# A context turned by 32x32 blocks on VectorE, probability copies on two engines, and a new static order, in a gated cross-attention model on eight cores

## The diff under test

- The last flow unit and the cross-attention of layer 1 (TURNED) skip `otc`, `otT` and `ctxT`. A step `otn` on VectorE turns the 128x256 context out of PSUM by 32x32 blocks, takes the reciprocals, multiplies all 256 columns, and turns back by blocks. Its projection is two matmuls with weights whose rows are laid out with zero rows between heads; the bias of the last flow unit's context goes into `fa` as one more matmul.
- Eight of the copies of cross-attention probabilities in layer 0 go from ScalarE to VectorE (`st` in BY_DVE), and five more score tiles of layer 0 go the way of X_BY_ACT.
- TensorE's waits for the banks, the experts' weights and the small weights move from the head of the experts to ahead of the last turn, `('xT', 'M', 0)`.
- Some modelled durations and arrival times change, and TURNS, LIFT and the seed are new; so the order of nearly all steps on all engines is new.
- Small weights of the late stages share one tile with two helpers of the biases, and are loaded only after the helpers were used.

```diff
-X_BY_ACT = [(0, 0, 0), (0, 0, 1), (0, 0, 3), (0, 1, 0), (0, 1, 2), (0, 2, 1), (0, 3, 0), (0, 3, 1), (1, 0, 0), (1, 0, 1)]
+X_BY_ACT = [(0, 0, 0), (0, 0, 2), (0, 0, 3), (0, 1, 0), (0, 1, 1), (0, 2, 0), (0, 2, 1), (0, 2, 2), (0, 2, 3), (0, 3, 0), (0, 3, 1), (0, 3, 2), (0, 3, 3), (1, 0, 0), (1, 0, 1)]
+TURNED = [('F', 5, 0), ('X', 1, 0)]
...
-                work['st', kind, c, t, g, 0] = [pe(1070), act(512)]
+                work['st', kind, c, t, g, 0] = [pe(1070), by(('st', kind, c, t, g, 0), 512)]
...
+        if (kind, c, t) in TURNED:
+            work['otn', kind, c, t] = [('DVE', 1.45, 1.50)]
+            return
...
-        work['load_f', c] = [('SP', .9, .9), dma(1.25, 2.9)]
+        work['load_f', c] = [('SP', .9, .9), dma(1.25, 4.6)]
...
-        return [('st', 'F', 0, 1, 0, 0)]
+        return [('st', 'F', 0, 1, 0, 0)] + [('prepT',)] * bool(TOGETHER)
...
-          ... ('prep', 0): 12.0, ('prepb', 0): 12.0, ('xv', 1): 12.0, ('kb', 'X', 1, -1): 12.0}
+          ... ('bz',): 8.6, ('prep', 0): 14.5, ('prepb', 0): 14.5, ('xv', 1): 17.0, ('kb', 'X', 1, -1): 17.0}
...
+        TOT, TON = (KRS[:, 256 * n:256 * n + 256] for n in range(2))
+        CTH = KX[:, 0:256].rearrange("p (a t) -> p a t", a=2)
...
                 elif k == 'xT':
                     ln = ('ln',) + s_[1:]
+                    if s_[1] == 'M':
+                        for uses in bank_uses:
+                            if uses[-1] != s_:
+                                W(*bank_left(uses[-1]))
+                        pe.wait_ge(sems['load_m'], 16 * 5)
+                        pe.wait_ge(sems['moe_in'], total['moe_in'])
...
+                    if ('X', L, t) in TURNED:
+                        W('context_ready', ('otn', 'X', L, t))
+                        for a in range(2):
+                            last = pe.matmul(bank[:, 0:P], CTH[:, a, :], XWO1[:, a, :], start=(a == 0), stop=(a == 1))
...
                 elif k == 'fin':
-                    pe.matmul(bank[:, 0:P], CTXT[nth[ct] % 2][:], WO[:, NN - 1, :], start=False, stop=True).then_inc(sems['fin_written'], 1)
+                    W('context_ready', ('otn', 'F', NN - 1, 0))
+                    for a in range(2):
+                        last = pe.matmul(bank[:, 0:P], CTH[:, a, :], WO5[:, a, :], start=False, stop=(a == 1))
...
             def pe_moe():
-                for uses in bank_uses:
-                    W(*bank_left(uses[-1]))
-                pe.wait_ge(sems['load_m'], 16 * 5)
-                pe.wait_ge(sems['moe_in'], total['moe_in'])
+                W(read(('xT', 'M', 0)), ('xT', 'M', 0))
...
+                elif k == 'st':
+                    W('st_written', s_)
+                    if pt_nth[s_] >= NPT:
+                        W('pv_done', pv_of(pt_order[pt_nth[s_] - NPT]))
+                    dve.tensor_copy(pt(s_)[0:SK, :, :], bank[0:SK, :].rearrange("p (a t) -> p a t", a=4)).then_inc(sems['x_moved'], 1)
...
+                elif k == 'otn':
+                    _, kind, c, t = s_
+                    H, d = HEADS[kind], DH[kind]
+                    W('pv_done', last_pv(kind, c, t))
+                    link(dve.transpose(TOT, BANK[in_bank['pv', kind, c, t, 0][0]][:, 0:2 * P]))
+                    o, to = (a.rearrange("p (h e) -> p h e", h=H) for a in (TOT, TON))
+                    link(dve.reciprocal(REC[0][:, 0:H], o[:, :, d]))
+                    link(dve.tensor_tensor(to, o, REC[0][:, 0:H].unsqueeze(2).broadcast_to([P, H, 2 * P // H]), ALU.mult))
+                    dve.transpose(CTH, TON).then_inc(sems['context_ready'], 1)
```

More of the change, by code:

```diff
@@ L45 @@
 BY_DVE = [
[3 rows of a table removed]
-    ('otc', 'F', 1, 1), ('otc', 'F', 1, 2), ('otc', 'X', 0, 0), ('otc', 'X', 0, 1), ('otc', 'X', 0, 2), ('prep', 2), ('prep', 3), ('prep', 4),
-    ('prep', 5), ('prepB',), ('qx', 'F', 1, 1, 1), ('qx', 'F', 4, 0, 0), ('qx', 'F', 5, 0, 0), ('vb', 2), ('xT', 'X0', 2), ('xq', 0, 1), ('xq', 0, 2),
-    ('xq', 1, 0),
[6 rows of a table added]
 ]
@@ L83, in max_heads, with context_of @@
     return (GM * g, GM) if (c, t) in HALVES else (0, 2 * GM)
+def context_of(*unit):
+    return ('otn' if unit in TURNED else 'ctxT',) + unit
 def query_step(kind, c, t):
@@ L191, in spread_by @@
 def spread_by(step, n):
-    return ('DVE', 0.00058 * n + 0.16, 0.00058 * n + 0.24) if step in BY_DVE else ('ACT', 0.00098 * n + 0.11, 0.00098 * n + 0.21)
+    return ('DVE', 0.00058 * n + 0.21, 0.00058 * n + 0.28) if step in BY_DVE else ('ACT', 0.00098 * n + 0.11, 0.00098 * n + 0.21)
 def pool(*ops):
@@ L224, in attention @@
                 n = max_heads(c, t, g)[1]
-                work['mp', kind, c, t, g], work['mT', kind, c, t, g] = [dve(0, 0) if c else dve(4 * n, 0, 0)], [pe(134), spread_by(('mT', kind, c, t, g), P * n)]
+                work['mp', kind, c, t, g], work['mT', kind, c, t, g] = [('DVE', .55, .50) if c else ('DVE', .78, .72)], [pe(134), spread_by(('mT', kind, c, t, g), P * n)]
             for g in range(2):
@@ L234, in norm @@
     def norm(tag, t):
-        work['ls', tag, t], work['ln', tag, t], work['xT', tag, t] = [('DVE', .61, .73), ('Pool', .63, .63)], [('DVE', .26, .28)], [pe(260), by(('xT', tag, t), 128)]
+        work['ls', tag, t], work['ln', tag, t], work['xT', tag, t] = [('DVE', .61, .73), ('Pool', .63, .63)], [('DVE', .30, .30)], [pe(260), by(('xT', tag, t), 128)]
     for L in (0, 1):
@@ L325, in needs @@
         return [('st', kind, c, t) + divmod(pvb(kind, c) * j + i, KTILES[kind]) for i in range(pvb(kind, c))] + ([('pv', kind, c, t, j - 1)] if j else [('vb', c)] if c == NN - 1 else [])
-    if k == 'otc':
+    if k in ('otc', 'otn'):
         return [last_pv(*a)]
@@ L332, in needs @@
     if k == 'wox':
-        return [('ctxT', 'X') + a, ('xb',) + a]
+        return [context_of('X', *a), ('xb',) + a]
     if k == 'wo':
@@ L369, in needs @@
     if k == 'fa':
-        return [('wo', NN - 2, 0), ('pn', NN - 1), ('gate',)]
+        return [('wo', NN - 2, 0), ('pn', NN - 1), ('gate',), biases(NN - 1)]
     if k == 'fin':
-        return [('fa',), ('ctxT', 'F', NN - 1, 0)]
+        return [('fa',), context_of('F', NN - 1, 0)]
     if k == 'gate':
@@ L395, in bank_back @@
         return ('fin',), 1
-    return (('otc',) + a[0:3], 0) if k == 'pv' and a[3] == 0 else None
+    return (('otn' if a[0:3] in TURNED else 'otc',) + a[0:3], 0) if k == 'pv' and a[3] == 0 else None
 def rings(s_, last):
@@ L432 @@
 LOADED = {('ls', 'X0', 0): 3.5, ('ls', 'X0', 1): 6.3, ('ls', 'X0', 2): 6.3, ('ls', 'X0', 3): 6.3, ('kb', 'X', 0, -1): 5.0, ('xT', 'X0', 0): 5.3, ('xv', 0): 8.4, ('tg',): 8.6, ('xb', 0, 0): 7.0,
-          ('load_f', 0): 6.7, ('load_sel', 'K'): 6.7, ('load_sel', 'Q'): 6.7, ('load_sel', 'R'): 6.7, ('prep', 0): 12.0, ('prepb', 0): 12.0, ('xv', 1): 12.0, ('kb', 'X', 1, -1): 12.0}
+          ('load_f', 0): 6.7, ('load_sel', 'K'): 6.7, ('load_sel', 'Q'): 6.7, ('load_sel', 'R'): 6.7, ('bz',): 8.6, ('prep', 0): 14.5, ('prepb', 0): 14.5, ('xv', 1): 17.0, ('kb', 'X', 1, -1): 17.0}
 TURNS = [
-    ('F', 1, 1), ('F', 5, 0), ('F', 0, 1), ('F', 1, 3), ('F', 2, 1), ('F', 1, 2), ('F', 0, 0), ('F', 2, 3), ('X', 1, 0), ('F', 0, 3), ('F', 2, 2),
-    ('F', 1, 0), ('F', 2, 0), ('F', 4, 0), ('X', 0, 3), ('F', 3, 0), ('X', 0, 2), ('X', 0, 1), ('F', 0, 2), ('X', 0, 0),
+    ('X', 0, 3), ('X', 0, 2), ('F', 0, 1), ('F', 1, 1), ('F', 5, 0), ('F', 1, 2), ('F', 0, 3), ('F', 3, 0), ('F', 1, 3), ('F', 1, 0), ('F', 0, 0),
+    ('F', 2, 1), ('X', 0, 1), ('F', 4, 0), ('X', 1, 0), ('F', 0, 2), ('F', 2, 3), ('F', 2, 0), ('F', 2, 2), ('X', 0, 0),
 ]
-UNIT_STEPS = ('qx', 'qw', 'qr', 's', 'mp', 'mT', 'st', 'pv', 'otc', 'otT', 'ctxT')
+UNIT_STEPS = ('qx', 'qw', 'qr', 's', 'mp', 'mT', 'st', 'pv', 'otc', 'otT', 'ctxT', 'otn')
 LIFT = {
[12 rows of a table removed]
-    'load_f 1': 4.6, 'load_f 2': -16.1, 'load_f 3': -10.7, 'load_f 4': 3.5, 'load_f 5': 4.3, 'load_moe': -2.0, 'load_moe ': 84.7, 'load_moe 0': -7.7,
[3 rows of a table removed]
-    'load_moe 9': 37.3, 'load_sel': 23.2, 'load_sel ': 13.9, 'load_sel K': 0.3, 'load_sel Q': -1.0, 'load_sel R': -18.4, 'load_sel_e': -26.4,
[16 rows of a table removed]
-    'prep F4': -31.8, 'prep F5': 7.0, 'prepB': -27.2, 'prepB ': 8.5, 'prepT': 2.6, 'prepT ': -32.3, 'prepb': -10.8, 'prepb 0': 46.7, 'prepb 5': 81.6,
[23 rows of a table removed]
[11 rows of a table added]
+    'load_f 1': 39.3, 'load_f 2': -2.3, 'load_f 3': 5.6, 'load_f 4': 17.8, 'load_f 5': 8.2, 'load_moe': 16.7, 'load_moe ': 153.0, 'load_moe 0': -4.0,
[3 rows of a table added]
+    'load_sel': 40.7, 'load_sel ': 7.2, 'load_sel K': 37.0, 'load_sel Q': 8.2, 'load_sel R': -4.2, 'load_sel_e': -11.6, 'load_sel_e ': 30.3,
[14 rows of a table added]
+    'prep F3': 11.3, 'prep F4': 29.8, 'prep F5': -57.5, 'prepB': 0.5, 'prepB ': 1.4, 'prepT ': 2.1, 'prepb 0': -18.2, 'prepb F0': 20.1,
[23 rows of a table added]
 }
@@ L647, in copied, with pt_made @@
     def copied(unit):
+        if unit in TURNED:
+            return 'context_ready', ('otn',) + unit
         otc = ('otc',) + unit
```

(78 more changed lines are left out.)

## The program it belongs to

```python
def cross(x, y):                       # both layers
    q, k, v = x @ wq + bq, y @ wk + bk, y @ wv + bv      # split into 16 heads of 8
    attn = softmax(q k^T / sqrt(8))
    return (attn v) @ wo + bo
def flow(inputs):                      # layer 0
    for c in range(6):
        q = ew[c, 0] * (nodes[in_q] @ We[eq] + be[eq])   # k and v alike
        o = mha(q, k, v, Wq[c], Wk[c], Wv[c], Wo[c])     # softmax over all 512 rows of the sequence
        nodes[c] = act_w[c] * o + q
    return layernorm(nodes[5]) * ln_g + ln_b
x = x + tanh(g_xattn[0]) * cross(layernorm(x), ctx)
x = x + tanh(g_ffn[0]) * flow(layernorm(x))
x = x + tanh(g_xattn[1]) * cross(layernorm(x), ctx)
x = x + tanh(g_ffn[1]) * experts(layernorm(x))           # router, top 8 of 64, shared expert
```

## Baseline

| | us |
|---|---|
| median of 3 runs | 238.77 |
| lowest, highest | 238.41, 258.13 |
| the profiled execution | 239.29 |
| span of its slowest core | 237.5 |
| spans of its eight cores | 232.8 to 237.5 |

### Its profile

One profiled execution on the slowest core, in us unless ns is written; L12 is line 12 of the kernel. 1 busy time (PEld: TensorE's weight loads), 2 busy tenths in 40 slices (PEclk: granted clock), 3 DMA queues, 4 the chain that ended last, 5 costly groups with the idle time before them and its releaser, 6 DMA issues. The chain is left out here.

```text
span 237.5 us, 7481 instructions; the slowest of 8 cores (232.8 to 237.5 us)
## 1 busy us (share of the span) xinstructions
PE 218.2 (92%) x2822; PEld 175.5 (74%) x2822; DVE 161.7 (68%) x419; ACT 132.3 (56%) x293; POOL 60.8 (26%) x107
## 2 busy tenths in 40 slices
PE   6909999999999998999989999999999889989996
PEld 5608788787888775676568765777787777779995
DVE  4712779798989659999933698998759044256472
ACT  3314798245876862973788447849576505343300
POOL 6510406984602460630510680000000020000000
PEclk9999999999999999999999999999999999999999
DMA  6799800544769567459459457700340000000000
GB/s 97 122 170 343 278 7 6 135 97 116 208 150 284 128 196 178 131 170 218 112 138 238 103 182 177 239 0 3 110 163 0 3 3 0 3 0 3 0 1 14
DMA packets 24979, 26.86 MB, mean 113 GB/s; under 512 B 13248, under 2 KB 19136, under 8 KB 24320
## 3 DMA queue, kind: packets, MB, share of 16 engines
q1 hardware_dynamic: 24832, 26.25, 42.1%
q10 hardware_dynamic: 112, 0.13, 0.2%
HBM read 20.02 MB, written 6.36 MB: 111 GB/s over the span
## 5 line engine op out<-in xcount | busy, mean ns | idle before, releaser
L1283 ACT ACTIVATE pt<-bank 128x512 f32<-128x512 f32 x112 | 57.3, 616 | 6.4 <-PE bank L1016 6.0
L1508 DVE TENSOR_REDUCE nm<-bank 128x1 f32<-128x512 f32 x88 | 55.5, 682 | 4.3 <-PE bank L990 4.1
L1016 PE MATMUL bank<-qaf,kaf 112*128 112x128 bf16 x480 | 33.5, 219 | 0.3
L1016 PEld LDWEIGHTS bank<-qaf,kaf 112*128 112x128 bf16 x480 | 28.4, 98 | 5.2 <-issue 1.7
L1034 PE MATMUL bank<-pt,vf 128*32 128x128 f32 x896 | 30.4, 276 | 0.2 <-DVE nm L1508 0.2
L1034 PEld LDWEIGHTS bank<-pt,vf 128*32 128x32 f32 x896 | 22.7, 109 | 4.8 <-ACT pt L1283 1.5
L990 PE MATMUL bank<-kaf,qaf 96*128 96x512 bf16 x88 | 24.6, 380 | 0.5 <-issue 0.4
L1675 POOL TENSOR_TENSOR rstd<-ve,neghalf 128x1 f32<-128x1 f32 x11 | 6.1, 557 | 72.3 <-DVE ve L1337 58.2
L890 PE MATMUL bank<-q_consts 128*128 128x128 f32 x130 | 21.1, 293 | 0.6 <-DVE nm L1508 0.4
L1511 DVE TENSOR_REDUCE ft<-bank 128x4 f32<-128x512 f32 x32 | 20.3, 680 | 0.9 <-PE bank L996 0.8
L890 PEld LDWEIGHTS bank<-q_consts 128*128 128x128 f32 x130 | 17.6, 200 | 2.5 <-issue 1.0
(11 more groups left out here) (193 smaller groups left out, 409.6 us busy)
## 6 DMA issues: line engine op xcount, KB each, us to landing
kaf<-k_parts SPq DMA_DIRECT2D x5, 768.0 KB, 7.2
edge<-in_f_edges SPq DMA_DIRECT2D x6, 384.0 KB, 12.3
wg<-in_moe_gate SPq DMA_DIRECT2D x8, 256.0 KB, 5.7
wu<-in_moe_up SPq DMA_DIRECT2D x8, 256.0 KB, 6.9
edge<-in_moe_down SPq DMA_DIRECT2D x8, 256.0 KB, 5.1
qaf<-q_parts SPq DMA_DIRECT2D x10, 192.0 KB, 3.0
k_parts<-kp SPq DMA_DIRECT2D x5, 384.0 KB, 3.2
k_parts<-kp SPq DMA_DIRECT2D x5, 256.0 KB, 3.6
```

What stands on the lines that cost most here:

```text
L1016: last = pe.matmul(bank[:, P * r:P * r + P], kk[0:KROWS, h, P * kt:P * kt + P], q[0:KROWS, h, :], start=True, stop=True)
L1283: act.activation(pt(s_)[:, :, :], bank[:, :].rearrange("p (a t) -> p a t", a=4), ACT.Exp, scale=float(DH[kind]) ** -0.5).then_inc(sems['ex ...
L1508: dve.tensor_reduce(m[:, h:h + 1], bank[:], AX.X, ALU.max, negate=True).then_inc(sems[read(s_)], 1)
```

## Expected

It took TensorE, busy 92% of the span (partly fillers), as the bound. From 238.8 us it took 1.3 us for the tail and the moved waits and 1.5 us for the order: 236.0 us, range 232.5 to 239.5.

## Measured

Change in run time: +1.4%.

| | before | after |
|---|---|---|
| median of the runs, us | 238.79 | 241.24 |
| lowest, highest, us | 238.41, 258.13 | 240.89, 242.63 |
| ratio, 95% interval | | 1.0139 [1.0113, 1.0165] |
| the profiled execution, us | 239.29 | 241.41 |
| spans of its eight cores, us | 232.8 to 237.5 | 233.3 to 239.6 |

A forecast was written before the change was run, and what follows sets the result against it.

The forecast's parts named there:

- term for the order: Step order ahead of the serial tail: cross-attention drawn forward fills TensorE's wait for the first flow weights, counted as -1.5 us.
- term for the tail: Serial stretch behind last flow unit and second cross-attention, plus waits ahead of the experts: -1.0 and -0.3, together -1.3 us.
- TensorE's 5.5 us wait for the first weights: TensorE's one long wait, for the first flow weights; the new plan can fill it with first-layer cross-attention.
- strongest case on the other side: New order meets late transfers and bank releases; TensorE waits 3 to 4 us more mid-kernel, about 241 us; no separate chance.
- The four operations on VectorE: Turn, reciprocal, product, turn in each tail path: about 1.5 us with gaps, saving 0.75 us twice.
- A block turn: Each of the two turns on VectorE in a tail path, estimated at 0.4 us.
- the two paths: Last flow unit and second cross-attention: 0.75 us saved twice, second projection pair costing about 0.25 us twice, net -1.0 us.
- the waits moved ahead of the experts: Before the router's matmul, 0.35 us of pure issue in the chain of waits; moving them takes about 0.3 us off.

## Afterwards

### Why the prediction was wrong

The forecast was 236.0 us, 1.2% faster, in a range of 232.5 to 239.5; it came out at 241.24 us, 1.4% slower (ratio 1.0139 [1.0113, 1.0165]). It looked at the right two places, the new order and the serial tail. Its term for the order had the wrong sign, and its term for the tail was too large.

**The main cause of the slowdown is where the new order puts one transfer.** The weights of the last flow node, 640 KB, were issued at 18.5 us on the slowest core before, with the other weights, and are issued at 40.9 us after, among the writes and reads through DRAM that carry node 0's queries and keys. These land later (in the median of each core a write of keys takes 2.9 to 3.7 us; 2.0 to 2.8 us with the load out of the way). TensorE waits 1.3 to 5.5 us per core for node 0's scores, against 0 to 1.7 us before, and six cores of eight run 3.4 to 6.8 us at half clock. With these transfers alone issued early, behind the other weights, the changed kernel went from ratio 1.0139 to 1.0030 [0.9947, 1.0114]; with the last steps' old order and fillers in the tail besides, it was 1.0027 [0.9981, 1.0073]. The first of these intervals just touches that of the change, the second is clear of it. The mean of the eight cores' spans is steadier than the slowest core: it was 236.5 to 236.7 us in the four executions of the changed kernel and 234.5 to 235.6 us in the four with the load alone moved, though in another series, in which the kernel before ran 0.7 us faster too.

Two things about this cause stay open. The clock still halved near 55 us on two cores of eight in the one kernel and on five in the other, so the early load brings the keys in time but does not by itself keep the clock up. And the repairs in the tail, added to it, brought nothing that the times show.

**The term for the order, -1.5 us, failed.** The prediction said that the new plan fills TensorE's 5.5 us wait for the first weights with cross-attention drawn forward. It did: that wait is gone, and the first layer's cross-attention ended 9.6 us earlier on the slowest core, 6 us in the median of cores. The step that failed is taking part of this as won. The keys of node 0 were not ready any earlier (the last of them landed at 49.9 us in the median of cores, 50.0 before, and 48.4 with the load out of the way). So TensorE came sooner to a point where it had to wait, with nothing left to run, and the flow's first exponential started 1.0 us later on the slowest core. The wait moved from the first weights to the queries and keys. That the drawn-forward work had covered these round trips was not tested by itself; it fits that waits of 0.6 to 2.8 us remain when the load is out of the way, where the old order with the new tail has 0 to 0.9 us. With the new tail, the old order measured 0.9965 and 0.9960 and the new one 1.0139: the new order costs about 1.7%, some 4 us, where 1.5 us were to be gained. The prediction named late transfers and a wait in the middle as its strongest case on the other side, at 241 us, which is what came; but it left that time outside its range.

**The tail, -1.3 us, was right in kind and too large.** With the old order kept and only the new tail, the stretch from the last node copy to the router's matmul took 25.2 us for 25.9, a gain of 0.73 us. The four operations on VectorE were priced at 1.5 us with their gaps; from the first turn to the projection it took 1.68 and 1.82 us. A block turn was priced at 0.4 us and took 0.45. So the two paths gained 0.38 and 0.23 us where 1.0 us together was forecast. Of the 0.3 us forecast for the waits moved ahead of the experts only 0.11 us was left, as 0.20 us of them showed again in front of the last turn. And one cost was not in the sum at all: under the block turns TensorE sits idle for 1.75 us, without the fillers that the old steps carried; on 3 of 8 cores of the changed kernel the clock then halves, and the same stretch takes 1.1 us more. With fillers put there, in the old order, no core showed this, and the kernel was faster than before: ratio 0.9960 [0.9924, 0.9995].

**In the changed kernel even the tail's 0.7 us is not seen.** From the flow's first exponential to the router's matmul the best core takes 148.8 us before and after, against 148.0 us with the old order and the new tail. The new order gives the gain back somewhere in this stretch; putting back the order of the last unit's steps recovered at most 0.2 us of it. Where the rest lies was not found. Nor was it tried whether the probability copies on VectorE cost or gain by themselves.

On the clock, the Trainium skill's page "TensorE: Matmul & The Clock Gate", section "HAM oscillation", describes a wait for data that leaves the compute behind it at the low clock. The runs agree: with fillers in the waits for node 0's data no core dropped there, where six had. They add that a clock kept up is not yet a faster kernel: in that run the keys landed 1.2 us later, for a reason that is not shown, and it measured 1.0164 [1.0078, 1.0251].

### What to carry to other kernels

Work that fills one wait may be covering another: before it is drawn forward, look for what it hid where it stood. When a static order is made anew, read the transfer queue's order by itself, and issue bulk loads that nobody needs yet so that they have landed before short round trips begin that the next matmuls wait for; here they did so when they went out with the other weights. When a chain moves from TensorE to another engine, TensorE's idle time under it needs its fillers anew. A wait read on the slowest core (5.5 us here) can be far shorter on the others (from 1.0 us), so look at all cores before counting on it.

### What the runs showed of the hardware

- Behind the idle 1.75 us under the block turns the clock halved on some cores and not on others: on 14 of the 32 cores of the four kernels that had it unfilled (3, 2, 5 and 4 of 8), and on none of the 16 of the two that had it filled. Each cost 1.1 us.
- A load of 640 KB on the same queue in front of writes of 32 to 96 KB made them slower to land: the median write of keys took 2.9 to 3.7 us on the 16 cores of the two kernels that had it there, and 2.0 to 2.8 us on the 16 cores of the two that had it early.
- The block turn of 128x256 fp32 took 0.45 us from PSUM and 0.45 us from SBUF alike.
- The eight cores of one execution reach the flow's first exponential at times up to 5 us apart (54.7 to 59.6 us with the load moved early), while what follows up to the router's matmul can be almost equal (148.0 to 148.1 us on seven cores, 149.6 on one, in the old order with the tail filled). The wait for the first weights alone is 1.0 to 5.5 us in the kernel before. The metric is the slowest core, so the luck of the early transfers is in every one of these times.
